# Two-layer graph network: the setup before the main loop is reordered, with the first 24 chunks of edges indexed on their own

**Profile.** How to read it: one execution, slowest core, us unless ns; L and a number is a source line. 1 busy time by engine, 2 the same in 40 slices (tenths; PEclk the granted TensorE clock), 3 DMA queues, 4 the chain that set the end, 5 groups by cost and what they waited for, 6 DMA issues and landing times.

```text
span 2126.6 us, 69831 instructions
## 1 busy us (share of the span) xinstructions
PE 1701.9 (80%) x23108; PEld 1304.0 (61%) x23108; DVE 1445.6 (68%) x4073; ACT 832.5 (39%) x2148; POOL 1506.5 (71%) x1590
## 2 busy tenths in 40 slices
PE   3687766677677887889888888898888889998796
PEld 2454444455555665667666666676677667786685
DVE  7877555866668666686676677675876667676344
ACT  1444443443444343444344344343544334443112
POOL 6777777777777777777777777777777777777500
PEclk8788788887888888898889899998999998999898
DMA  4345344433443445544444455444344444555793
GB/s 118 92 142 186 102 140 141 134 116 99 128 131 110 136 145 153 153 126 136 144 146 124 114 149 160 144 136 145 108 146 111 127 144 112 148 162 161 225 351 130
DMA packets 188946, 301.89 MB, mean 142 GB/s; under 512 B 64358, under 2 KB 120599, under 8 KB 182459
## 3 DMA queue, kind: packets, MB, share of 16 engines
q1 hardware_dynamic: 124822, 242.30, 33.5%
q0 software_dynamic: 50112, 51.41, 12.2%
q10 hardware_dynamic: 13669, 3.79, 0.7%
HBM read 188.03 MB, written 109.32 MB: 140 GB/s over the span
## 4 chain that ended last, share of the span: by engine, by line
PE 39%; POOL 19%; issue 17%; DVE 7%; DMA 7%; ACT 3%; ACTq 2%; DVEq 1%; SPq 1%; POOLq 0%
POOL gathered_rows L678 19%; PE coefs_ps L1129 5%; PE types_ps L1032 4%; PE dense_ps L1032 4%; PE node_ps L1032 4%; PE sums_ps L1032 4%; DMA gathered_rows<-in_x,idx 4%; PE coefs_ps L1145 3%; DMA acc_room<-block_table 3%; PE coefs_ps L1096 3%; PE sums_ps L1062 2%; PE sums_ps L1047 2%; ACT room L843 2%; DVE first_room L1603 2%; ACTq L836 1%
## 5 line engine op out<-in xcount | busy, mean ns | idle before, releaser
L678 POOL DMA_INDIRECT gathered_rows<-in_x,idx x1563 | 1479.1, 946 | 487.0 <-issue 466.1
L1603 DVE TENSOR_TENSOR first_room<-first_room,dve_ps 128x1024 bf16<-128x1024 bf16 x585 | 365.0, 678 | 0.0
L843 ACT COPY room<-dense_ps 128x294 f32 x390 | 168.7, 433 | 441.1 <-PE dense_ps L1032 386.5
L1047 PE MATMUL sums_ps<-gathered_rows,chunk_factors 128*32 128x64 f32 x3126 | 96.6, 250 | 271.9 <-issue 170.5
L1032 PE MATMUL dense_ps<-first_room 128*128 128x294 bf16 x1170 | 265.4, 317 | 32.3 <-DVE first_room L1603 21.7
L1598 DVE TENSOR_TENSOR first_room<-dve_ps,first_room 128x2352 bf16<-128x2352 f16 (+1 forms) x195 | 280.8, 1440 | 0.0
L1032 PE MATMUL types_ps<-first_room 128*128 128x294 bf16 x1170 | 268.9, 320 | 7.0 <-ACT room L843 6.5
L1032 PE MATMUL sums_ps<-first_room 128*128 128x294 bf16 (+1 forms) x1170 | 262.2, 317 | 9.8 <-ACT room L843 8.5
L1032 PE MATMUL node_ps<-first_room 128*128 128x294 bf16 x1170 | 257.1, 310 | 5.6 <-ACT room L843 5.2
L1047 PEld LDWEIGHTS sums_ps<-gathered_rows,chunk_factors 128*32 128x32 f32 x3126 | 61.7, 123 | 304.9 <-issue 180.6
L843 ACT COPY room<-node_ps 128x294 f32 x390 | 168.8, 433 | 188.7 <-PE node_ps L1032 80.0
(11 more groups left out here) (285 smaller groups left out, 3113.9 us busy)
## 6 DMA issues: line engine op xcount, KB each, us to landing
acc_room<-block_table SPq DMA_DIRECT2D x208, 374.5 KB
block_table<-room SPq DMA_DIRECT2D x11, 2621.5 KB
gathered_rows<-in_x,idx POOLq DMA_INDIRECT x1563
type_rows<-in_edge_type SPq DMA_DIRECT2D x260, 96.0 KB
first_room<-block_table SPq DMA_DIRECT2D x61, 374.5 KB, 6.1
block_table<-room SPq DMA_DIRECT2D x9, 2247.0 KB
block_table<-room SPq DMA_DIRECT2D x9, 1872.5 KB
block_table<-room SPq DMA_DIRECT2D x10, 1498.0 KB
```

The lines of the kernel that those rows point to most:

```text
L678: pool.indirect_dma_start(gathered_rows[:, s, j, 0:D], None, rows, bass.IndirectOffsetOnAxis(ap=idx[:, s, j:j + 1], axis=0)).then_inc(rows ...
L843: nc.scalar.copy(blocks_out[:, h % 2, :, bass.ds(offset, nodes)], dense_ps[j % 4][:, 0:nodes * TILES].rearrange("p (w h) -> p h w", h=TILE ...
L1047: last = nc.tensor.matmul(parts_ps[lane:lane + LANE, D * k:D * k + D], chunk_factors[:, q, c, :], gathered_rows[:, s, c, 0:D], start=True, ...
L1603: last = nc.vector.tensor_tensor(lo_hot[:, w, q0:q1, :, :], lo_hot[:, 2, q0:q1, :, :], part_of_weights(w), ALU.mult)
```

**Starting point.**

- median of 3 runs: 2130.43 us (2126.68 to 2130.49)
- the profiled execution's own time: 2128.42 us
- its span: 2126.6 us
- TensorE busy: 1701.9 us (80%)
- GpSimd busy: 1506.5 us (71%), of which 1479.1 in 1563 gathers of 946 ns (line 678)
- VectorE busy: 1445.6 us (68%)
- ScalarE busy: 832.5 us (39%)

**Reference program.**

```
layer 0: msg[e] = edge_weight[e] * sum_b w_comp[type[e], b] * (x[src[e]] @ W0[b])      (4 bases b)
         x = layernorm(x + relu(segment_sum(msg, dst) + bias0))
layer 1: h = x @ W1;  deg[n] = 1 + sum of edge_weight over dst == n
         agg[n] = (h[n] + segment_sum(edge_weight * h[src], dst)[n]) / deg[n]
         out = layernorm(x + agg + b1)
```

**Change tried.** Odd rows: every load or store of n rows where n isn't a multiple of 16 is cut in two, the multiple of 16 and the rest (67, 27 and 106 rows); the waits count the additional loads. The source rows are loaded in two parts, the first 4 blocks (`TURN`) with a semaphore of their own. ScalarE casts these 4 blocks, TensorE turns them, and ScalarE copies them out and makes the indices of groups 0, 1 and 2 at once; then it issues its small loads, casts the rest of the sources and the destinations, and copies out all 11 other banks, those of destinations and weights too. Behind that it loads its table for the square root and clears `acc0`, which GpSimd did. GpSimd issues the first 24 gathers ahead of its wait for `bases_spread`, its iota and its loop. TensorE turns all 12 banks in one go and does the spreading and the `starts` products behind. VectorE zeroes the last block first and clears the rest of `room` just ahead of its wait for the destinations. In the first 15 steps ScalarE makes the index of the next step behind the copy of the parts of this one.

```diff
         def load_rows(queue, a):
...
-            queue.dma_start(to[:, 0:BLOCKS - 1, :], rows[0:whole, :].rearrange("(t p) e -> p t e", p=P)).then_inc(rows_loaded[a], 16)
+            cuts = (0, TURN, BLOCKS - 1) if a == SRC else (0, BLOCKS - 1)
+            for t0, t1 in zip(cuts, cuts[1:]):
+                loaded = first_rows_loaded if (a, t0) == (SRC, 0) else rows_loaded[a]
+                queue.dma_start(to[:, t0:t1, :], rows[t0 * P:t1 * P, :].rearrange("(t p) e -> p t e", p=P)).then_inc(loaded, 16)
 
             queue.wait_ge(room_zeroed, 1)
-            queue.dma_start(to[0:LEFT, BLOCKS - 1, :], rows[whole:CHUNKS, :]).then_inc(rows_loaded[a], 16)
+            for p0, p1 in even(LEFT):
+                queue.dma_start(to[p0:p1, BLOCKS - 1, :], rows[whole + p0:whole + p1, :]).then_inc(rows_loaded[a], 16)
...
         @block.gpsimd
-            nc.gpsimd.memset(acc0[:, :, :], 0.0).then_inc(acc_zeroed, 1)
-
-            pool.wait_ge(bases_spread, 1)
-            nc.gpsimd.iota(deg_iota, ...)
-            passes = load_passes(pool)
...
+            for s in range(U):
+                gather_group(s, s, CH, x[:, :])
+            pool.wait_ge(bases_spread, 1)
+            nc.gpsimd.iota(deg_iota, ...)
+            passes = load_passes(pool)
             pool.sem_inc(counts_reset, 1)
...
-                with pool.Fori(0, ITERS) as i:
+                with pool.Fori(1, ITERS) as i:
...
         @block.scalar
             load_rows(act, SRC)
+            act.wait_ge(first_rows_loaded, 16)
+            nc.scalar.copy(rows[:, 0:TURN, :], rows[:, 0:TURN, :].bitcast(i32)).then_inc(rows_are_float[SRC], 1)
+            take_sources(0)
+            act.wait_ge(sources_ready, 1)
+            for s in range(U):
+                index_group(rows_read, s, s, s, CH, 1)
...
+            act.wait_ge(rows_loaded[SRC], 48)
+            nc.scalar.copy(rows[:, TURN:BLOCKS - 1, :], rows[:, TURN:BLOCKS - 1, :].bitcast(i32)).then_inc(rows_are_float[SRC], 1)
+            nc.scalar.copy(rows[0:LEFT, BLOCKS - 1, :], rows[0:LEFT, BLOCKS - 1, :].bitcast(i32)).then_inc(rows_are_float[SRC], 1)
+            act.wait_ge(rows_loaded[DST], 48)
...
+            for m in range(1, TURNS):
+                take_sources(m)
+            for a, to, taken in ((DST, dests, edges_ready), (WEIGHT, weights, weights_ready)):
+                for m in range(TURNS):
...
+                    act.wait_ge(rows_turned, at + 1)
+                    nc.scalar.copy(to[:, t * P:t * P + n], turn_ps[at % 2][:, 0:n]).then_inc(taken, 1)
             act.wait_ge(params_zeroed, 2)
             nc.scalar.activation(std[:, 0:1], zero[:, :], ACT.Sqrt)
...
+            for h in range(HALF):
+                last = nc.scalar.copy(acc0[:, h, :], zero[:, 0:1].to_broadcast([P, NPAD]))
+            last.then_inc(acc_zeroed, 1)
...
                 for step in range(2, FIRST_STEPS):
-                    if step >= U:
-                        index(*divmod(step, U))
                     copy_part(step - 2, step % 2, 1)
+                    if step + 1 < FIRST_STEPS:
+                        index(*divmod(step + 1, U))
...
         @block.tensor
+            pe.wait_ge(rows_are_float[SRC], 1)
+            turn_rows(SRC, range(1))
+            pe.wait_ge(rows_are_float[SRC], 3)
+            turn_rows(SRC, range(1, TURNS))
+            pe.wait_ge(rows_are_float[DST], 2)
+            turn_rows(DST, range(TURNS))
+            pe.wait_ge(rows_loaded[WEIGHT], 48)
+            turn_rows(WEIGHT, range(TURNS))
+
+            pe.wait_ge(diag_ready, 4)
...
         @block.vector
-            nc.vector.memset(room[:, 3 * BLOCKS * P:2 * BLK], 0.0)
             nc.vector.memset(edge_rows[:, :, BLOCKS - 1, :], 0.0).then_inc(room_zeroed, 1)
...
-            dve.wait_ge(dst_loaded, 48)
+            nc.vector.memset(room[:, 3 * BLOCKS * P:2 * BLK], 0.0)
+            dve.wait_ge(dst_loaded, 64)
...
-                nc.vector.tensor_copy(rows[:, 0:BLOCKS - 1, :], rows[:, 0:BLOCKS - 1, :].bitcast(i32)).then_inc(rows_are_float[a], 1)
...
-                    nc.vector.tensor_copy(edges[:, COLUMN[a], t * P:t * P + n], turn_ps[turned % 2][:, 0:n]).then_inc(edges_ready, 1)
```

More of the change, by code:

```diff
@@ L694, in gather_all @@
                 step0 = (k + passes if layer else k) * STEPS
+                rows = table[:, :] if layer else x[:, :]
                 if layer:
                     reset_counts(k + passes)
+                    for s in range(U):
+                        gather_group(step0 + s, s, CH, rows)
                 else:
@@ L699, in gather_all @@
                         reset_counts(k)
-                rows = table[:, :] if layer else x[:, :]
-                with pool.Fori(0, ITERS) as i:
+                        for s in range(U):
+                            gather_group(step0 + s, s, CH, rows)
+                with pool.Fori(1, ITERS) as i:
                     for s in range(U):
@@ L740, in _, with take_sources, index_group @@
             load_rows(act, SRC)
+            rows = edge_rows[:, SRC, :, :]
+            def take_sources(m):
+                t = m * TURN
+                n = min(TURN * P, CHUNKS - t * P)
+                act.wait_ge(rows_turned, m + 1)
+                nc.scalar.copy(sources[:, t * P:t * P + n], turn_ps[m % 2][:, 0:n]).then_inc(sources_ready, 1)
+            def index_group(done, step, g, s, chunks, count):
+                act.wait_ge(done, slot_is_free(step))
+                nc.scalar.copy(idx[:, s, 0:chunks], sources[:, bass.ds(g * CH, chunks)]).then_inc(idx_ready, count)
+            act.wait_ge(first_rows_loaded, 16)
+            nc.scalar.copy(rows[:, 0:TURN, :], rows[:, 0:TURN, :].bitcast(i32)).then_inc(rows_are_float[SRC], 1)
+            take_sources(0)
+            act.wait_ge(sources_ready, 1)
+            for s in range(U):
+                index_group(rows_read, s, s, s, CH, 1)
             edge = P * CH
@@ new lines, in turn_rows @@
+            def turn_rows(a, banks):
+                for m in banks:
+                    n = (SRC, DST, WEIGHT).index(a) * TURNS + m
+                    if n >= 2 * TURNS + 2:
+                        pe.wait_ge(weights_ready, n - 2 * TURNS - 1)
+                    elif n >= TURNS + 2:
+                        pe.wait_ge(edges_ready, n - TURNS - 1)
+                    elif n >= 2:
+                        pe.wait_ge(sources_ready, n - 1)
+                    for t in range(m * TURN, min(m * TURN + TURN, BLOCKS)):
+                        rows = min(P, CHUNKS - t * P)
+                        at = t % TURN * P
+                        last = nc.tensor.transpose(turn_ps[n % 2][:, at:at + rows], edge_rows[0:rows, COLUMN[a], t, :], ident[0:rows, 0:rows])
+                    last.then_inc(rows_turned, 1)
@@ new lines, in _ @@
+            pe.wait_ge(rows_are_float[SRC], 1)
[7 more added lines that the diff above has]
+            pe.wait_ge(diag_ready, 4)
+            for h in range(2):
+                n = P if h == 0 else GROUPS - P
+                nc.tensor.matmul(node_ps[:, P * h:P * h + n], ones[:, 0:P], diag[:, h, 0:n], start=True, stop=True)
+                last = nc.tensor.matmul(node_ps[:, 256 + P * h:256 + P * h + n], ones[:, 0:P], diag[:, 2 + h, 0:n],
+                                        start=True, stop=True)
@@ L1005, in _ @@
+            pe.wait_ge(weights_ready, TURNS)
             pe.wait_ge(wc_ready, 3)
```

169 lines of the change are left out of this document (67 added, 102 removed).

**Forecast.** GpSimd's unbroken gather stream, then TensorE from 1740 us, was taken to bound the kernel, so only group 15's start mattered: 187.97 to 165.3, 22.7 us, taken as 22, from the 2128.4 and 2130 baselines; forecast 2107 us, range 2102 to 2117.

**Effect.** Change in run time: -1.2%.

| | before | after |
|---|---|---|
| median, 6 runs each, side by side | 2130.31 us (2124.94 to 2132.83) | **2105.05 us** (2099.23 to 2107.26) |
| ratio | | **0.9881**, 95% 0.9867 to 0.9896 |
| profiled execution (span) | 2128.42 (2126.6) | 2103.78 (2102.0) |
| last gather of the first layer ends | 1994.68 | 1972.03 |

The change saves 25.3 us by the medians, 24.6 between the two profiled executions. In these, 22.65 are there when the last gather ends; the other 2.0 fall in the 130 us behind it, where the change touches only the load and the store of the last rows.

What follows compares the result with a forecast made beforehand.

Steps and rivals of the forecast that it cites:

- D: How much earlier line 1512, VectorE's loop start, comes: 15.6 us by the sum, 14.5 taken, low end 8.7.
- The two chains and their maximum: Groups 3 and 15 start at the later of GpSimd's gather stream (43.1, 163.2) and the loop (43.4, 165.3).
- The clearing as the last wait: In the setup, ScalarE's clearing of acc0 ends last, at 33.3, by 0.8 us, and holds the loop's start.
- The keys: VectorE's first key operation in the setup: 26.5, from bases at 20.6 and 6.6 us less some 0.7 of waiting.
- The stall of the first gather: First gather, from 8.8, held beside VectorE's clearing of `room` to near 13.4; stream free at 43.1 instead of 39.
- The type rows: SP's type loads at the loop's start: needed 6 us behind first issue instead of 10, the next thing to be late.
- The split of the source rows: ScalarE's first load of 4 blocks lands in 5 us; by the skill's rule it would land at 9.7, changing 0.5.
- The odd rows: SP's issue of the destinations' odd 27 rows, 5.71 us, cut into 16 and 11 rows at 0.5 each.
- The wait for group 7: TensorE's wait of 2.87 us for that gather goes, moving the loop chain at group 15 from 168.2 to 165.3.
- a late loop: Rival: the loop starts later than thought (D 8 to 12), gain 14 to 19, 2110 to 2116 us; chance 0.15.
- half of the lead given back: Rival: VectorE and ScalarE stretch before group 15, leaving 7 to 12 us, 2117 to 2122; chance 0.07.
- The mechanism that was to make it slower: Rival: TensorE's granted clock from 1740 to 1900 us falls to 0.76, 153 us become 189, total 2135; chance 0.05.

Runs made afterwards that it cites:

- clear_late: Kernel after, with the second half of ScalarE's clearing of acc0 moved out of the setup into step 3 of the first loop: 2099.63 us, ratio 0.9859.
- after_again: The kernel after, unchanged, run a second time as yardstick for variants beside it: 2108.91 us, ratio 0.9897.
- both: Kernel after, with the early index also in the regular loop and half of the clearing in step 3: 2106.57 us, ratio 0.9875.
- index_late: Kernel after, but in the first 15 steps ScalarE writes a group's indices at its own step, not one earlier: 2114.67 us, ratio 0.9925.
- gathers_late: Kernel after, but GpSimd issues its first 24 gathers behind the wait for bases_spread, iota and register load: 2118.17 us, ratio 0.9935.
- both_again: The kernel of both, unchanged, run a second time: 2098.42 us, ratio 0.9853.
- odd_whole: Kernel after, but the last rows of each load (27, 67 and 106) are one DMA again: 2111.95 us, ratio 0.9918.
- clear_gpsimd: Kernel after, but GpSimd clears acc0 again ahead of its first gathers and ScalarE doesn't: 2117.26 us, ratio 0.9926.
- before_odd: Kernel before, with only the cut of odd rows into a multiple of 16 and a rest added: 2129.46 us, ratio 1.0001.

**Why the prediction was right.**

| step | predicted | measured |
|---|---|---|
| indices of groups 0 to 2 are ready | 8.0 | 8.84 |
| first gather starts / ends | 8.8 / 13.4 | 9.60 / 10.70 |
| GpSimd free for group 3 | 43.1 | 40.05 |
| copies of the 12 banks end | 20.6 | 22.75 |
| clearing on ScalarE: us, end | 11.2, 33.3 | 10.90, 35.07 |
| VectorE's keys; flag | 26.5; 31.6 | 26.33; 31.43 |
| line 1512's counterpart (D) | 35.0 or 36.1 (14.5) | 36.92 (13.7) |
| group 3 | 43.4 | 44.01 |
| group 15 | 165.3 | 166.65 |
| gain by the profiled executions | 22 | 24.6 |

- **The two chains and their maximum** are right, and the experiments show each part's share in them. The forecast rests on the loop: D was 0.8 us off, group 3 0.6 and group 15 1.4.
- **The clearing as the last wait** is right, by clear_late. It ends 1.8 late because the copies do (22.75, past the high end of 22). They were late by the landing of the destinations: their cast was to end at 12.6, but it waited 1.57 us for the DMA and started at 12.74 only (0.89 and 12.04 in after_again, whose copies end 0.7 earlier).
- **The keys were right by luck.** The bases came at 22.20 instead of 20.6, and from there to the keys it took 4.13 us instead of the 5.9 taken from the rows of the kernel before, where TensorE ran at half its rate (granted clock 0.50 from 28 to 32). The two errors cancel (26.33 against 26.5). Where TensorE stays at the lower rate the keys come at 28.46 (first profile of both). The clearing of both halves ends last even then, as index_late shows: the clearing ends at 34.17 and line 1540 starts at 36.02.
- **The second table load.** A load (1.28) took place at 3.11, ahead of the first rows, and cost nothing; the one priced in stands at 22.76.
- **The stall of the first gather was wrong.** The gather at 9.60 took 1.10 with the clearing of `room` beside it (9.56 to 14.20), not 4.6. Two rows were misread. The iota of 686 columns takes 3.85 us by itself: it did so again with no clearing beside it. And the gather of 2.60, at 58.21, ran beside two VectorE operations, first a tensor_tensor with both inputs in SBUF, then a tensor_scalar. In the kernel before, and the second of them in the kernel after, where the held gather is that from 45.27 to 47.06:
```profile
57.91 1.76 DVE L1528 TENSOR_TENSOR first_room<-starts 1x1560 f32<-1x1560 int16 x1
59.71 0.96 DVE L1531 TENSOR_SCALAR offsets<-first_room 1x1560 int32<-1x1560 f32 x1
```
```profile
45.95 0.96 DVE L1559 TENSOR_SCALAR offsets<-first_room 1x1560 int32<-1x1560 f32 x1
```
  Both gathers end 0.14 to 0.15 behind the tensor_scalar. At the usual 0.94 the first would have ended at 59.15, before the tensor_scalar began, so the tensor_tensor held it first. Ten profiles agree: a gather that starts within the tensor_tensor ends behind the tensor_scalar (1.78 to 2.60), one that starts 0.14 ahead of it takes 0.96 (44.01).
  The page quoted in the prediction speaks of operations in a 2-port mode or with two SBUF inputs. A memset has no input, so the page never bore on the clearing; it does bear on this tensor_tensor. SBUF — State Buffer (Who interferes with whom) in the Trainium skill says that on trn2 copy, cast and tensor_scalar can take the shared ports, that a tensor_tensor with both inputs in SBUF contends with GpSimd's reads, that whoever issues first gets the shared pair for the whole instruction, and that anything else with at most one input doesn't contend. The traces agree: 12.60 for the tensor_scalar behind GpSimd's memset, 1.79 and 2.60 for the gathers behind the tensor_tensor, 1.10 beside the clearing, as for the first gather of gathers_late, which has no clearing beside it. The error cost 3 us on the chain that didn't bind; in clear_late, where the loop comes earlier, it would have been the sum.
- **The type rows**, named as the next thing to be late, held nothing in the kernel after. In both_again, where the loop starts 3.5 us earlier, VectorE waits 0.39 us for them (its operation at 36.11).
- **Line 1366** was to fall to 0.25; its counterpart took 1.91, held to the end of that iota (6.63). 1.7 us on VectorE, hidden by TensorE's transposes.
- **VectorE's clearing of `room`** started at 9.56, not 7.8; hidden likewise.
- **The split of the source rows** landed the first blocks by 5.28, where 5 was taken, and the others by 9.93. So the prediction's reading of the rule on transfers that serialize, that the first blocks land with the rest, did not hold; one landing after the other is no evidence against the rule itself. What held the indices was TensorE, which started its transposes at 6.68, behind the iota.
- **The odd rows** were priced too low: 16 and 11 rows still hold SP 1.75 (for the destinations) and 6.16 (for the weights), and 96 and 10 rows 7.81, not 0.5 each. The weights landed in time all the same. What the cut saves is the sources' landing, and odd_whole puts it at 7.3 us of group 15.
- **The wait for group 7** (2.87): gone, the read at 108.69 has none before it. It is 14.8 us earlier, 1.0 more than group 0; the index of group 15 is 16.05 earlier (165.65), so 2.4 of the 2.87 arrived beyond D.
- **The excess over the forecast, 2.6 us**, is two terms that were not in the sum: 2.2 from a shorter wait before group 177 (4.45 to 2.28) and 2.0 behind the last gather, less 0.7 missing at group 15 (21.3 against 22) and 0.8 lost from there to group 176. What the 2.0 come from is not shown. Nothing points to the odd rows at the end: odd_whole, where they are uncut, has the shortest span behind its last gather (128.6). The first 45 us behind the last gather, as stretches of the kernel before, of the kernel after, and of both (first profile):
```profile
1994.70:2039.70 45.00, 39.52 (x472) 36.13 (x474) 15.49 (x65) 2.36 (x5) 10.53 (x10) 0.79 0.95 318
```
```profile
1972.00:2017.00 45.00, 37.94 (x518) 34.33 (x515) 16.68 (x68) 2.36 (x5) 10.55 (x11) 0.89 0.97 340
```
```profile
1969.10:2014.10 45.00, 38.79 (x407) 34.85 (x408) 13.69 (x55) 2.36 (x5) 10.57 (x11) 0.73 0.91 304
```
  At a granted clock of 0.79, 0.89 and 0.73 TensorE gets 472, 518 and 407 products done; the rest of the span behind the last gather is 131.9, 129.9 and 137.6 us. Over all profiles it goes from 128.6 to 140.5. It goes with the clock only in the main: clear_gpsimd has 0.80 and the longest, index_late 0.89 and 131.8, so the cause is not shown. Of the difference between two profiles of one kernel it is a large part: 4.0 us between those of after, whose spans differ by 3.3, and 5.0 of 8.6 between those of both.
- **The rivals.** Group 15 at 166.65 excludes a late loop (168.9 or more) and half of the lead given back. The mechanism that was to make it slower, a lower clock from 1740 to 1900, didn't act: 0.99 there.

**What to carry to other kernels.**

Where a stream and a loop meet at one point, a part of the change is worth what it takes off the later of the two: work out both chains with each part left out, before crediting any part. When a wait is hidden behind another, look for the next: the same early index carried on through the loop, and half a clearing moved into a hole of 6.7 us, gave another 4 to 6 us at the last gather. Compare such variants at the last point that the change can move, here the last gather, since the stretch behind it scatters by 12 us, and look at the durations of the same products in both profiles before believing a difference of 3 us in a setup.

**What the runs showed of the hardware.**

- A TensorScalar of 176 columns, 0.25 us alone, took 12.60 beside a GpSimd memset and 1.91 beside an iota, each time until just behind its end; a VectorE memset beside indirect gathers cost them nothing (0.94 each behind the first).
- A gather that starts within a VectorE tensor_tensor of 1x1560 with both inputs in SBUF is held to the end of the tensor_scalar right behind it: 2.60 us in the kernel before, 1.79 in the kernel after, instead of 0.94.
- GpSimd's iota of 686 columns of f32 took 3.85 us in each profile, against 0.26 for 143 columns.
- One DMA of 27 rows held SP 5.71 us in the kernel before and 10.34 in odd_whole; one of 16 and one of 11 together 1.75 for the destinations, but 6.16 for the weights right behind (0.74 and 3.21 in before_odd).
- ScalarE's zero copy of 6379 columns takes 5.45 us, 0.85 ns a column.
- TensorE's level in the setup can differ between two executions of one kernel: two products of 504 columns in 2.05 or 1.11 us, 3 us of the setup in both. The granted clock reads 1.00 up to its first recorded change (between 32 and 36 us in both), also over the products that take the longer time.
